# One exponential per row of two heads in place of three pieces, in two cross attentions

**Profile.** One profiled execution on the slowest core, in us unless ns is written; L12 is line 12 of the kernel. 1 busy time (PEld: TensorE's weight loads), 2 busy tenths in 40 slices (PEclk: granted clock), 3 DMA queues, 4 the chain that ended last, 5 costly groups with the idle time before them and its releaser, 6 DMA issues. The chain is left out here.

```text
span 4072.1 us, 58835 instructions
## 1 busy us (share of the span) xinstructions
PE 3013.7 (74%) x19113; PEld 2390.8 (59%) x19113; DVE 2309.0 (57%) x6887; ACT 1951.6 (48%) x4297; POOL 864.5 (21%) x631
## 2 busy tenths in 40 slices
PE   4888886897791116999999973765999999925354
PEld 2555553665571115999999951554888888814354
DVE  4555553514414433888888755215888888745543
ACT  1444442332234424777777730214777777625465
POOL 1000000101003420000000000004666666535241
PEclk7999997797695557999999985877999999958677
DMA  3444330010013433111111000125111111068774
GB/s 92 102 93 97 89 80 5 2 39 7 12 31 126 142 119 120 41 42 49 46 41 41 29 6 11 34 58 163 58 56 54 60 60 59 15 172 225 186 183 112
DMA packets 193822, 301.34 MB, mean 74 GB/s; under 512 B 18433, under 2 KB 143722, under 8 KB 193050
## 3 DMA queue, kind: packets, MB, share of 16 engines
q1 hardware_dynamic: 168986, 209.68, 17.9%
q0 software_dynamic: 24576, 88.44, 8.7%
HBM read 214.87 MB, written 40.82 MB: 63 GB/s over the span
## 5 line engine op out<-in xcount | busy, mean ns | idle before, releaser
L729 POOL TENSOR_TENSOR sb_p<-sb_side_rows,sb_mask_rows 112x500 f32<-112x500 f32 x384 | 507.0, 1357 | 1544.2 <-DMA sb_side_rows<-side_rows 1309.9
L755 DVE TENSOR_TENSOR sb_pt_lo<-ps,sb_pt_hi 125x448 fp32r<-125x448 f32 x800 | 496.5, 621 | 252.6 <-ACT sb_pt_hi L686 251.8
L692 ACT ACTIVATE sb_p<-sb_p,sb_less_max 112x500 f32<-112x500 f32 (+1 forms) x768 | 548.2, 714 | 106.8 <-DVE sb_less_max L774 106.7
L686 ACT ACTIVATE sb_pt_hi<-ps 125x448 fp32r<-125x448 f32 x800 | 433.8, 542 | 342.0 <-PE ps L598 340.2
L598 PEld LDWEIGHTS ps<-sb_ident,sb_p 112*125 112x125 f32 x3200 | 463.9, 189 | 100.9 <-issue 59.4
L598 PE MATMUL ps<-sb_ident,sb_p 112*125 112x112 f32 x3200 | 476.5, 271 | 27.9 <-DVE sb_pt_lo L755 25.7
L586 PE MATMUL ps<-sb_ct_hi,sb_q_hi 128*112 128x500 f32 (+2 forms) x896 | 383.6, 428 | 70.7 <-DVE sb_ct_lo L742 46.9
L2161 PE MATMUL ps<-sb_weighed,sb_ident 112*112 112x128 f32 x1536 | 218.6, 294 | 269.3 <-ACT sb_weighed L2147 263.8
L2161 PEld LDWEIGHTS ps<-sb_weighed,sb_ident 112*112 112x112 f32 x1536 | 189.8, 189 | 298.2 <-ACT sb_weighed L2147 298.1
L587 PE MATMUL ps<-sb_ct_hi,sb_q_lo 128*112 128x500 f32 (+2 forms) x896 | 326.8, 365 | 0.0
L588 PE MATMUL ps<-sb_ct_lo,sb_q_hi 128*112 128x500 f32 (+2 forms) x896 | 326.2, 364 | 0.0
(11 more groups left out here) (291 smaller groups left out, 5484.9 us busy)
## 6 DMA issues: line engine op xcount, KB each, us to landing
sb_keys<-sb_k_high SPq DMA_DIRECT2D x128, 187.5 KB, 3.9
sb_raw<-ctx SPq DMA_DIRECT2D x32, 750.0 KB
qk<-sb_qk_a SPq DMA_DIRECT2D x8, 1792.0 KB, 6.6
sb_q_lo<-qk SPq DMA_DIRECT2D x32, 448.0 KB, 3.3
sb_raw<-ctx1T SPq DMA_DIRECT2D x16, 778.0 KB, 5.7
sb_w<-f_w SPq DMA_DIRECT2D x48, 256.0 KB, 2.9
sb_ct<-ctxT SPq DMA_DIRECT2D x16, 750.0 KB, 4.5
sb_keys<-sb_k_low SPq DMA_DIRECT2D x64, 187.5 KB, 4.0
```

What stands on the lines that cost most here:

```text
L686: act.activation(pt_hi[b][:], ps[0:KT, TURN_BANK + s % 2, 0:QW], ACT.Copy).then_inc(sg["pt_high"], 1)
L692: act.activation(p[u][:, k0:k1], p[u][:, k0:k1], ACT.Exp, bias=less_max[:, u:u + 1], accum_out=part_sum[:, g % 2, r, j:j + 1]).then_inc(sg ...
L729: pool.tensor_tensor(p[slot_of(g, r)][:, k0:k1], side_rows[:, hp, k0:k1], mask_rows[:, k0:k1], ALU.add).then_inc(sg["biased"], 1)
L755: dve.tensor_tensor(pt_lo[b][:], ps[0:KT, TURN_BANK + s % 2, 0:QW], pt_hi[b][:].bitcast(F32), ALU.subtract).then_inc(sg["pt_low"], 1)
```

**Timings so far.**

| what | before |
|---|---|
| time, median of 3 runs | 4065.08 us (4060.28 to 4069.95) |
| the profiled execution | 4073.89 us, span 4072.1 us |
| 1900 to 2000 us (second attention): PE, DVE, ACT busy, PEclk | 98.52, 80.95, 73.39 us of 100, 1.00 |
| 3000 to 3100 us (third attention): PE, DVE, ACT, POOL busy, PEclk | 95.81, 82.32, 71.58, 66.86 us of 100, 1.00 |
| whole span: PE, DVE, ACT, POOL busy | 74%, 57%, 48%, 21% |
| exponentials in both (L692, 768 pieces) | 548.2 us, mean 714 ns |

**Computes.**

```python
q, k, v = split_heads(x @ Wq), split_heads(ctx @ Wk), split_heads(ctx @ Wv)
scores = jnp.einsum('bhid,bhjd->bhij', q, k) * scale   # a3 adds a bias of head, query, key and a mask
probs = jax.nn.softmax(scores, axis=-1)                # over 1556 keys in a1, over 1500 in a3
out = jnp.einsum('bhij,bhjd->bhid', probs, v)          # then the heads are merged and projected
```

**Modification.** One exponential covers all 1556 or 1500 keys of a row, with one sum per row. It is issued in the slot in which the first of three pieces was. A tile's transposition waits for the exponentials of the whole group; before, the first four tiles waited for the first pieces, the next four for the second, and the rest for the third. The reduction of three partial sums to a total, and the tile `total`, are gone. GpSimd's bias pieces and the pieces of the row split stay as they were.

```diff
         for g in (s // NT, s // NT + 1, s // NT + 2):
             for r in range(R):
-                for j in range(NP):
-                    last_chunk = (r * NC + NC - 1) * NT // (R * NC)
-                    if 0 <= g < GROUPS and (g - 1) * NT - AHEAD + last_chunk + 1 + j == s:
-                        yield g, r, j
+                last_chunk = (r * NC + NC - 1) * NT // (R * NC)
+                if 0 <= g < GROUPS and (g - 1) * NT - AHEAD + last_chunk + 1 == s:
+                    yield g, r
...
-                    pe.wait_ge(sg["exp_done"], exps_of_tile(g, k))
+                    pe.wait_ge(sg["exp_done"], (g + 1) * R)
...
-                def exponent(g, r, j):
+                def exponent(g, r):
                     u = slot_of(g, r)
                     act.wait_ge(sg["max_ready"], g * R + r + 1)
-                    k0, k1 = piece_cols(j)
-                    act.activation(p[u][:, k0:k1], p[u][:, k0:k1], ACT.Exp, bias=less_max[:, u:u + 1],
-                                   accum_out=part_sum[:, g % 2, r, j:j + 1]).then_inc(sg["exp_done"], 1)
+                    act.activation(p[u][:, 0:NK], p[u][:, 0:NK], ACT.Exp, bias=less_max[:, u:u + 1],
+                                   accum_out=part_sum[:, g % 2, r:r + 1]).then_inc(sg["exp_done"], 1)
...
                 def invert(g):
-                    dve.wait_ge(sg["exp_done"], piece_no(g, R - 1, NP - 1) + 1)
-                    if g:
-                        dve.wait_ge(sg["inverted"], g)
-                    dve.tensor_reduce(total[:], part_sum[:, g % 2, :, :], X, ALU.add).then_inc(sg["totalled"], 1)
-                    dve.wait_ge(sg["totalled"], g + 1)
+                    dve.wait_ge(sg["exp_done"], (g + 1) * R)
                     if g:
                         dve.wait_ge(sg["inverse_turned"], g)
-                    dve.reciprocal(inverse[:], total[:]).then_inc(sg["inverted"], 1)
+                    dve.reciprocal(inverse[:], part_sum[:, g % 2, :]).then_inc(sg["inverted"], 1)
```

More of the change, by code:

```diff
@@ L452, in piece_cols @@
         return pieces[j][0] * KT, min(pieces[j][1] * KT, NK)
[L454 to L458, removed]
     def score_start(g):
@@ L495, in stage_row_attention @@
         less_max = sb("less_max", [TP, P_SLOTS])
-        part_sum = sb("part_sum", [TP, 2, R, NP])
-        total = sb("total", [TP, R])
+        part_sum = sb("part_sum", [TP, 2, R])
         inverse = sb("inverse", [TP, R])
```

**Effect.** The edit cost 1.1% of the run time.

The kernel after took 4116.72 us (median of 4 runs, 4102.23 to 4128.36) beside 4067.51 us before (4060.28 to 4080.45): a ratio of 1.0114, 95% interval 1.0091 to 1.0136, so 37 to 55 us slower. The forecast had the direction, 4077 us in a range up to 4092 us; the loss was larger than that.

A forecast was written before the change was run, and what follows sets the result against it. TensorE was taken to set the time in the steady part of both attentions. About 0.65 us more waiting in each of 28 batches gave 18 us at most, taken as 12 us: 4077 us, range 4061 to 4092 us.

The forecast's parts named there:

- the sum per batch: Both attentions' steady part: VectorE starts 0.85 us later less 0.2 us, so TensorE waits about 0.65 us more per batch.
- ScalarE's saving: One exponential per row saves some 0.95 us of ScalarE, about 240 us over 256 rows, nearly all idle time gained.
- The late queries: Next batch's high queries stand behind the first row's exponential on ScalarE, so VectorE starts their split 0.85 us later.
- slack of about 1 us: Elsewhere, a late high part has about 1 us to spare, since a tile is used two slots after being turned.
- The credit for the dropped reduction: On VectorE, the reduction no longer done takes 0.2 us off the 0.85 us later start.
- The discount for the second attention: Part of the delay may be absorbed there, where fewer waits end last: 12 us instead of 18 us at most.
- The strongest way to the other side: Slack absorbs the later split, low-part waits shorten by a third: 4055 us; 13% for faster by over 0.2%.

**Why the prediction was right in its direction and too small in its size.**

**The cause.** Merging three exponentials into one made the kernel 1.14% slower (0.91 to 1.36%) because ScalarE works in order, and one block of 1.59 us in place of pieces of 0.71 to 0.75 us delays the next batch's queries, and in the second attention a chunk of its context, on their way to VectorE. VectorE has hardly a gap in that stretch, and TensorE, which sets the time, waits for it: its wait for VectorE's spread inverse grew from 8.3 to 15.1 us in 600 us of the second attention, and that for low parts from 21.6 to 32.2 us in 600 us of the third. With only the first two rows of each group in pieces again, the kernel took 4069.87 us beside 4062.79 us of the kernel before (ratio 1.0016); with only the last two in pieces it took 4101.55 us (ratio 1.0098).

**The step that failed** is the sum per batch. The prediction took 0.65 us of late work per batch (0.85 us for the queries less 0.2 us for a reduction that VectorE no longer does), held everything else to be covered by slack, and discounted 28 batches of it from 18 to 12 us. The traces show 1.49 us per batch in the second attention and 1.2 us in the third, 38 us over 28 batches. Of its terms of time, only the 0.85 us for the queries was sized rightly.

**ScalarE's saving is not on the path: right, but the saving was smaller than forecast.** Its busy time in the program fell from 1951.6 to 1807.7 us, by 144 us where the prediction had about 240 us. The prediction added up the lengths of instructions that overlap: in the kernel after, a readout started at 1945.91 us, 0.1 us before the end of its exponential, and the next instruction started 0.1 us before the end of the readout. With four instructions fewer in each of 256 rows, about 100 us of the forecast (an estimate from these starts) had been counted twice. TensorE, which the stages wait for, was not helped by it: it was busy 96.1 and 93.9 us in 100 in place of 98.5 and 95.8.

**The late queries: right, and right in size.** The prediction gave ScalarE's longer block as 0.85 us later queries. VectorE's wait before their split went from 0.43 to 1.31 us in the second attention and from 0.31 to 1.16 us in the third.

**One wait was left out.** The prediction held that elsewhere there was slack of about 1 us. In the second attention the third context chunk stands behind the second row's exponential, which itself waited 1.81 us for its maximum (1.13 us before), and VectorE waited 0.61 us for the chunk where it had not waited before. With only the first row in pieces, so that the queries came on time, two batches still took 98.96 us against 97.97 us before and 100.94 us after: about 0.49 us per batch for this term.

**The credit for the dropped reduction was wrong.** The prediction took 0.2 us per batch off for the reduction that VectorE no longer does. With the reduction back and the last two rows in pieces, two batches took 100.94 us in the second attention and 97.43 us in the third, as they did without it (100.94 and 97.42 us). In the second attention the time saved became waiting for the context chunk (0.40 us with the reduction, 0.61 us without). In the third a context chunk took 1.52 us in place of 1.32 us behind it.

**One operation became longer.** In the third attention the low part of the queries took 2.02 us in place of 1.63 us in most batches. The same operation took 1.09 us in the second attention, where GpSimd is idle. The low part of a turned tile, which reads one of its two inputs from TensorE's result memory (PSUM), took 0.62 us in both stages. This points to GpSimd's bias additions beside the longer operation. The Trainium skill, "SBUF — State Buffer", "SBUF: two separate sides", says that VectorE with two SBUF inputs and a GpSimd operation that reads SBUF lock each other out of a shared port for a whole instruction; that fits a length that changes with the moment of the start (1.15 to 2.07 us in all runs), but no run took GpSimd's work away, so this cause is not shown. With 0.85 us more waiting this makes 0.85 + 0.39 = 1.24 us, and a batch of the third attention in fact took 1.2 us more.

**The discount for the second attention was wrong.** The prediction took 12 us in place of 18 us, since in the second attention few waits of TensorE showed and some of the delay might be absorbed. It lost more there than in the third: 0.88 for the queries plus 0.49 for the chunk plus 0.12 us per batch that was not followed up is 1.49 us, against 1.2 us. TensorE was busy 98.5 us in 100, and VectorE had already been the last to finish at one point per batch: that wait, for the spread inverse, grew from 8.3 to 15.1 us in 600 us, and that for low parts from 0.4 to 7.6 us. By the traces the sum is 21.3 + 16.8 = 38 us in the two stages, against 12 us forecast.

**The strongest way to the other side**, fewer waits and 4055 us, did not show: TensorE's waits for low parts grew in both stages (from 0.4 to 7.6 us and from 21.6 to 32.2 us in 600 us), and no wait for the spread inverse shrank by more than 0.4 us.

**What did not cost.** Transpositions that wait for a whole group's exponentials, and the context rows' splits that became late as well (their wait grew from 3.2 to 10.6 us in 12 batches), cost little or nothing: with the last two rows whole, both were there (10.7 us), and the time was within 0.31% of the kernel before.

**What stays open.** Putting the splits ahead of the whole-row exponentials took 4079.46 us (ratio 1.0045): the wait for the queries vanished, and a wait of 0.74 us for a turned tile's high part, which stands behind the block in either order, showed in its stead. So the block's place ahead of the splits is most of the cause; the rest is put down to its length in a crowded stretch by that one wait, and no run tested it alone. The 38 us by the traces lie at the lower end of the measured interval (37 to 55 us); whether anything outside the two stages takes part was not settled. From the third attention's last split of queries to the end, which is mostly code that no run changed, profiled executions took 603 to 615 us: 613.0 us before and 603.0 us after, so that the two profiled spans differ by only 28.3 us.

**What to carry to other kernels.**

Before merging small operations of an in-order engine into one, list what stands directly behind each of them, and who waits for it: here the 144 us saved on ScalarE, which was not on the path, bought no time, while the block's extra length was paid by the next consumer that had no gap. A merge can be made in part: here whole exponentials were nearly free for the last two rows of a group, although the split of the context rows waited behind one of them, and cost nearly the full loss for the first two, where VectorE had no gap to take the delay up. VectorE was only about 80% busy on average, and in that stretch it still passed the delays of its input on.

**What was not expected of the hardware.**

The same VectorE subtraction of 128 x 896 elements took 1.09 us beside an idle GpSimd and 1.15 to 2.07 us beside GpSimd's additions, with 1.63 us before and 2.02 us after as the usual lengths in the third attention. That its length goes by the moment at which it starts beside GpSimd's work is the likely reading; no run tested it.
